# A mixture-of-experts kernel: the expert with the most early tokens is run last, SP's counts are fetched ahead of the slots, and W2's low parts are cut beside the last pairs

## The chip, the core and the metric

The kernel runs on one core of one Trainium2 chip. The metric is device time in microseconds (us), smaller is better.

## What is computed

One layer of a small language-model tower for 16 sequences of 128 tokens, 256 features: embedding with layer norm, causal attention (16 heads, 4 key/value heads), and a mixture of 8 experts of which every token uses two. Cut to its core:

```python
emb = W_word[x] + W_pos + W_seg[seg];  h = norm(emb) * gamma + beta
h = h + attention(layernorm(h))        # rotary, normalised q and k, softmax
xf = layernorm(h)                      # 2048 tokens x 256
scores = xf @ W_gate + b_gate
val, idx = top_k(scores, 2)
for e in range(8):                     # each token through its two experts
    y_e = relu(xf @ W1[e] + b1[e]) @ W2[e] + b2[e]
h = h + sum over the two chosen e of val_e * y_e
```

## The kernel before

The sequences are taken as eight pairs. For each pair the embedding, attention and routing run as a software pipeline written out by hand: every engine has its own program, and semaphores order them. VectorE (DVE) walks `for i in range(-2, PAIRS + 7)`; in iteration i it works on the embedding of pair i+1, the attention inputs of pair i (`squared_norms`, `rotate_keys`, `norms`, `stage_queries`, `rotate_queries`), the attention outputs of pair i-2 (`normalise_outputs`, `residual`, `expert_statistics`), the routing of pair i-3 (`expert_means`, `route`) and the places of pair i-4 (`places`). An engine executes its instructions strictly in the order of its program, so a step that waits holds up all behind it.

`route(p)` finds each token's two experts. TensorE's `before(p)` counts, for every token, how many earlier tokens chose the same expert, and `places(p)` turns that into a row of the DRAM table `x_rows`, in which each expert has a region. POOL's `scatter(p, a)` then writes the tokens' rows there, four indirect DMAs a pair.

When all pairs are routed, TensorE sums the tokens of each expert, and DVE works out a table (12 steps counted by `table_steps`): every expert gets as many tiles of 128 rows as it needs, tiles are numbered through in the experts' order, and `slot_row` and `slot_col` say for each of 39 slots which rows and which expert it takes. Slots past the last tile work on padding. `write_padding` fills the rest of each expert's last tile, by eight DMAs from SP and ACT. `ring_wait` (three more steps, `ring_steps`) holds how many slots must have been sent before a token's first and second visit can be read: the first visit is to the one of its two experts that comes earlier, so no first visit is in the last expert's slots.

A slot loads 128 rows (SP, L344, four buffers), transposes them (TensorE, L752), splits them into a high and a low part (ACT `xT_hi`, DVE `xT_lo`, L1314), multiplies with W1 of its expert in three products a half (`up`), adds the bias (DVE L1335), works out where the results go (`to_row`, DVE L1338), transposes, splits and multiplies with W2 (`down`), adds the second bias (DVE L1355) and is sent by POOL to `y_rows` in DRAM (L470). SP's load of slot s waits for the transposes and the `to_row` of slot s-4. The column of W1 and W2 and the row of a slot are fetched from SBUF into a register of the engine that uses them.

After its slot loads SP fetches the eight values of `ring_wait` (L367), waits for the slots sent, reads the first visits (four DMAs of 512 KB, L378) and then the second visits (eight of 256 KB, L381). DVE adds them with the gates in `mix` (L1362), 16 + 16 instructions, and ACT writes the output in eight DMAs.

The expert weights are split into a high and a low part too. ACT rounds the high parts piece by piece in iterations 1 to 8 (`high_weights`); DVE subtracts them (`low_weights`, L1011), W1's four pieces in iterations 7 to 10 ahead of `embedding_scaled`, W2's four after the table. TensorE's first `up` waits for W1's, its first `down` for W2's.

TensorE's program holds products on a `blank` tile (`zeros`, L681) that only keep it busy where it would have nothing to do.

Of the kernel before, what the change touches and what calls it, by code (L numbers as in the profile page):

```python
# [16 lines left out]
P = 128  # L17
# [22 lines left out]
ROUTE_STEPS, CHOSEN_STEPS, TABLE_STEPS, RING_STEPS, SWAP_STEPS = 9, 2, 12, 3, 6  # L40
# [6 lines left out]
AHEAD = 3  # L47

# [32 lines left out]
def attention_moe_program(nc, x_idx, seg_idx, w_word, w_pos, w_seg, gamma, beta, w_qkv, w_proj,  # L81
# [4 lines left out]
    with ExitStack() as ctx:  # L86
# [85 lines left out]
        ends = sb("ends", [P, EXPERTS])  # L172
        slot_e = sb("slot_e", [P, SLOTS])
# [64 lines left out]
        to_row_ready, ring_steps, swap_steps = sem("to_row_ready"), sem("ring_steps"), sem("swap_steps")  # L238
        slot_sent = sems("slot_sent", YBUF)
# [64 lines left out]
        def _(sp):  # L304
# [177 lines left out]
        def _(pe):  # L482
# [97 lines left out]
            def before(p):  # L580
# [6 lines left out]
                if live(p + 2):  # L587
# [4 lines left out]
                nc.tensor.matmul(o, cb[:, B_ONES:B_ONES + P], seen.rearrange("p a e -> p (a e)"),  # L592
                                 start=False, stop=True).then_inc(before_ready, 1)
# [212 lines left out]
        def _(act):  # L806
# [183 lines left out]
        def _(dve):  # L990
# [221 lines left out]

            for i in range(-2, PAIRS + 7):
# [6 lines left out]
                if 0 <= i - 7 < PIECES:  # L1220
                    low_weights(w1_f, i - 7, i - 6)
# [41 lines left out]
            V.tensor_reduce(tiles[:], over[:], AX_X, ALU.add).then_inc(table_steps, 1)  # L1263

            tri = cf[:, C_TRI:C_TRI + EXPERTS * EXPERTS].rearrange("p (a b) -> p a b", a=EXPERTS)
            dve.wait_ge(table_steps, 2)
            V.tensor_tensor(before_e[:], bc(tiles[:], EXPERTS, 1), tri, ALU.mult).then_inc(table_steps, 1)
            dve.wait_ge(table_steps, 3)
            V.tensor_reduce(ends[:], before_e[:], AX_X, ALU.add).then_inc(table_steps, 1)

            dve.wait_ge(table_steps, 4)
            V.tensor_tensor(past[:], bc(slots, EXPERTS, 2), bc(ends[:], SLOTS, 1), ALU.is_ge).then_inc(table_steps, 1)
            dve.wait_ge(table_steps, 5)
# [3 lines left out]
            dve.wait_ge(table_steps, 7)  # L1277
# [20 lines left out]
            for c in range(PIECES):  # L1298
                low_weights(w2_f, c, PIECES + c + 1)
# [125 lines left out]
```

## Time and profile before

| | |
|---|---|
| three executions | 270.39, 274.8, 275.47 us, median 274.8 |
| the profiled execution | 270.21 us |
| its span | 268.4 us |
| busy in the span | PE 235.2, DVE 212.0, ACT 129.0, POOL 125.6 us |
| mean granted TensorE clock | 0.97 of full speed |

Times inside a profile count from the start of its span. An engine's busy share is an average over stages; the rows further down show single places. "Idle before" a row is the time in which its engine had nothing running, with what ended it. The pair stage lasts until about 158 us, the table and the landing of the scattered rows until 170, the slots until 248.6, and the rest is the mix and the output.

### The profile page before, as it was taken

Reading aid. Unit: us, or ns where it says so; the run is one execution under the profiler, and the core shown is the slowest. Engines: PE = TensorE matmul, PEld = TensorE weight load, DVE = VectorE, ACT = ScalarE, POOL = GpSimd, SP = SyncE. Lnnn points to the kernel's source line nnn. Section 1 sums busy time; section 2 is a strip of 40 time slices with the busy share of each in tenths; the row PEclk is TensorE's granted clock in tenths of the full one; section 3 lists DMA queues with packets and bytes.
Section 4 is the critical chain, followed back from the end, with each engine's and each line's share of the span. In section 5 each row is a group of like instructions: output and inputs, shape, how many; then the busy total and the mean of one; then the engine's idle time right before and its main releaser. Section 6 shows DMA issues by size and latency. Waiting matters only on the chain.

```text
span 268.4 us, 6012 instructions
## 1 busy us (share of the span) xinstructions
PE 235.2 (88%) x1474; PEld 159.4 (59%) x1482; DVE 212.0 (79%) x719; ACT 129.0 (48%) x263; POOL 125.6 (47%) x125
## 2 busy tenths in 40 slices
PE   7979979999999999999799899699999999999000
PEld 3433526464656465755456444499999999998000
DVE  2597768988999999959736779588788888888594
ACT  1022686888787968877663300234343333442000
POOL 4355565565668761606062573025445454545200
PEclk9999999999999999999999999999999999999855
DMA  6547555636943320201020237244445545541998
GB/s 202 189 155 197 167 105 141 163 75 182 313 77 98 46 75 4 79 0 60 22 79 7 74 115 201 79 118 110 131 126 151 130 111 124 156 130 45 281 364 302
DMA packets 28505, 34.79 MB, mean 130 GB/s; under 512 B 3828, under 2 KB 25977, under 8 KB 28220
## 3 DMA queue, kind: packets, MB, share of 16 engines
q1 hardware_dynamic: 17900, 18.83, 24.7%
q0 software_dynamic: 6576, 11.84, 16.6%
q10 hardware_dynamic: 4000, 3.77, 4.2%
q8 instruction: 14, 0.23, 0.4%
q14 instruction: 15, 0.12, 0.2%
HBM read 21.92 MB, written 13.42 MB: 132 GB/s over the span
## 4 chain that ended last, share of the span: by engine, by line
PE 37%; issue 26%; POOL 18%; DMA 8%; DVE 5%; ACT 3%; SPq 1%; DVEq 0%; POOLq 0%
POOL x_rows L441 10%; PE ps L488 6%; PE ps L489 6%; PE ps L490 6%; POOL h L387 5%; PE ps L664 4%; DMA qst<-x_rows 3%; POOL rstd L414 3%; PE ps L752 3%; DVE h L1362 3%; DMA prob<-y_rows 2%; PE ps L773 2%; PE ps L542 2%; PE ps L559 2%; DMA x_rows<-rows,dest 2%
## 5 line engine op out<-in xcount | busy, mean ns | idle before, releaser
L470 POOL DMA_INDIRECT y_rows<-yd,to_row x39 | 38.4, 984 | 48.2 <-DVE yd L1355 46.9
L441 POOL DMA_INDIRECT x_rows<-rows,dest x32 | 31.5, 983 | 32.2 <-DVE dest L1211 24.4
L830 ACT ACTIVATE prob<-ps,rn 128x512 f32<-128x512 f32 x64 | 38.7, 687 | 8.9 <-remote 8.2
L817 ACT ACTIVATE xT_hi<-ps 128x256 fp32r<-128x256 f32 x39 | 15.0, 385 | 40.9 <-PE ps L752 40.9
L681 PE MATMUL ps<-blank 128*128 128x512 f32 x64 | 32.5, 644 | 1.4 <-DVE blank L993 1.4
L488 PE MATMUL ps<-w_hi,xT_hi 128*128 x78 | 25.4, 326 | 0.6 <-ACT xT_hi L817 0.6
L488 PE MATMUL ps<-w_hi,yT_hi 128*128 x78 | 25.1, 322 | 0.1
L965 ACT ACTIVATE yT_hi<-ps 128x256 fp32r<-128x256 f32 x39 | 15.0, 386 | 21.1 <-PE ps L773 20.6
L1314 DVE TENSOR_TENSOR xT_lo<-ps,xT_hi 128x256 fp32r<-128x256 f32 x39 | 16.6, 425 | 10.7 <-ACT xT_hi L817 10.0
L414 POOL TENSOR_TENSOR rstd<-var_e,half 128x2 f32<-128x2 f32 x16 | 12.2, 764 | 27.3 <-DVE var_e L1022 27.2
L387 POOL DMA_INDIRECT h<-w_word,widx x16 | 21.9, 1369 | 6.6 <-issue 3.7
L664 PE MATMUL ps<-wq,xT 128*128 128x384 f32 x64 | 22.0, 487 | 0.8 <-ACT xT L817 0.8
L489 PE MATMUL ps<-w_lo,xT_hi 128*128 x78 | 22.0, 282 | 0.0
L490 PE MATMUL ps<-w_hi,xT_lo 128*128 x78 | 22.0, 282 | 0.0
L490 PE MATMUL ps<-w_hi,yT_lo 128*128 x78 | 22.0, 281 | 0.0
L489 PE MATMUL ps<-w_lo,yT_hi 128*128 x78 | 21.9, 281 | 0.0
L681 PEld LDWEIGHTS ps<-blank 128*128 128x128 f32 x64 | 12.2, 205 | 13.2 <-issue 11.5
L1017 DVE BATCH_NORM_STATS2 bn<-h 128x6 f32<-128x256 f32 x48 | 18.0, 417 | 0.4
L542 PE MATMUL ps<-qT,kT 32*128 32x512 f32 x128 | 18.3, 640 | 0.0
L1346 DVE SCALAR_TENSOR_TENSOR yT_lo<-ps,yT_hi 128x256 fp32r<-128x256 f32 x39 | 16.6, 424 | 1.4
L387 POOL DMA_INDIRECT h<-w_seg,sidx x10 | 16.3, 1626 | 3.0 <-issue 1.8
L752 PE MATMUL ps<-cf,qst 128*128 128x128 f32 x78 | 15.4, 279 | 2.3 <-DMA qst<-x_rows 2.2
(139 smaller groups left out, 559.9 us busy)
## 6 DMA issues: line engine op xcount, KB each, us to landing
qst<-x_rows SPq DMA_DIRECT2D x39, 129.0 KB, 2.4
w_lo<-w SPq DMA_DIRECT2D x4, 1024.0 KB, 5.7
biases<-b SPq DMA_DIRECT2D x2, 1024.0 KB, 7.2
prob<-y_rows SPq DMA_DIRECT2D x4, 512.0 KB, 5.7
later<-y_rows SPq DMA_DIRECT2D x8, 256.0 KB, 7.1
out<-h ACTq DMA_DIRECT2D x8, 256.0 KB, 3.1
h<-w_pos SPq DMA_DIRECT2D x2, 512.0 KB, 3.6
x_rows<-pad_rows SPq DMA_DIRECT2D x1, 903.0 KB, 13.7
```

Of the source, the lines that this page charges most:

```text
L387: nc.gpsimd.indirect_dma_start(out=h[:, t, :], out_offset=None, in_=table, in_offset=bass.IndirectOffsetOnAxis(ap=idx[:, t:t + 1], axis=0) ...
L414: nc.gpsimd.tensor_tensor(out_ap, in_ap, half[:, 0:2], ALU.pow).then_inc(done, 1)
L441: nc.gpsimd.indirect_dma_start(out=x_rows, out_offset=bass.IndirectOffsetOnAxis(ap=dest[:, t, k:k + 1], axis=0), in_=rows[:, t % (2 * RBUF ...
L470: nc.gpsimd.indirect_dma_start(out=y_rows, out_offset=bass.IndirectOffsetOnAxis(ap=to_row[:, t:t + 1], axis=0), in_=slot_y[:, n, :], in_of ...
L488: nc.tensor.matmul(out_ap, ah, bh, start=k == 0, stop=False)
L489: nc.tensor.matmul(out_ap, ah, bl, start=False, stop=False)
L490: last = nc.tensor.matmul(out_ap, al, bh, start=False, stop=k == n - 1)
L542: nc.tensor.matmul(bank(S_BANK + g), kT[r, a, :], qT[r, a, :], start=True, stop=False)
L664: last = nc.tensor.matmul(ps[:, QKV_BANK + a, 0:QKV], xT[:, k, a, :], wq[:, k, :], start=(k == 0), stop=(k == KC - 1))
L681: nc.tensor.matmul(bank(ZERO_BANK), blank[:, 0:P], blank[:], start=True, stop=True)
L752: last = nc.tensor.transpose(ps[:, SX + b, k * P:(k + 1) * P], slot_x[:, n, k * P:(k + 1) * P], ident)
L830: nc.scalar.activation(prob[:, a, g, :], bank(S_BANK + g), ACT.Exp, scale=rn[:, p % 2, c:c + 1]).then_inc(probs_ready[a], 1)
```

## The change

Four things are changed.

- The expert that has the most tokens in pairs 0 to 4 and the first tile of pair 5 is given the last tiles. TensorE counts them with one more product in `before(5)`, DVE copies the counts in `places(5)` and finds the expert in `last_expert` (six operations). The table grows from 12 to 20 steps, and `ring_wait` is worked out from two bounds, the tiles of all experts but the last and of all. Which of a token's two experts comes earlier now depends on the last expert too, so ACT works out a code for each slot with a Square of one column (`codes`), after four table steps of its own on DVE, and `to_row` compares that; it waits for `code_ready`. ACT's loop over slots, a loop of two slots before, is written out. The gates' swap takes 9 steps in place of 6.
- SP waits for `ring_steps` and fetches the eight counts between the first four slot loads and the loop over the others, in place of after all of them.
- In DVE's pair loop `low_weights` moves behind `places` (and `last_expert`), and takes two pieces an iteration: W1's in iterations 7 and 8, W2's in 9 and 10.
- W2's four pieces after the table are gone.

```diff
@@ SP
             for s in range(XBUF):
                 load_slot(first_rows[s], s)
+            sp.wait_ge(ring_steps, RING_STEPS)
+            sent = [sp.value_load(ring_wait[0:1, c:c + 1], min_val=16, max_val=16 * RINGS) for c in range(2 * YBUF)]
...
-            sp.wait_ge(ring_steps, RING_STEPS)
-            sent = [sp.value_load(ring_wait[0:1, c:c + 1], min_val=16, max_val=16 * RINGS) for c in range(2 * YBUF)]
@@ TensorE, before(p)
-                nc.tensor.matmul(o, cb[:, B_ONES:B_ONES + P], seen.rearrange("p a e -> p (a e)"),
-                                 start=False, stop=True).then_inc(before_ready, 1)
+                last = nc.tensor.matmul(o, cb[:, B_ONES:B_ONES + P], seen.rearrange("p a e -> p (a e)"),
+                                        start=False, stop=True)
+                if p == COUNTED:
+                    last = nc.tensor.matmul(ps[:, PLACE_BANK, 2 * EXPERTS:3 * EXPERTS], cb[:, B_ONES:B_ONES + P], seen[:, 0, :],
+                                            start=True, stop=True)
+                last.then_inc(before_ready, 1)
@@ ACT
+            def codes(s):
+
+                nc.scalar.activation(code[:, s:s + 1], slot_x[:, s % XBUF, D + 1:D + 2], ACT.Square,
+                                     bias=code_by[:, s:s + 1]).then_inc(code_ready, 1)
+
             for s in range(2):
                 rows_high(s, s, reused=False)
+            act.wait_ge(code_steps, 1)
             for s in range(2):
-                rows_high(s + 2, s)
-                hidden_high(s, s, reused=False)
-            whole = SLOTS - 2 - SLOTS % 2
-            with act.Fori(2, whole, 2) as s:
-                for b in range(2):
-                    rows_high(s + b + 2, b)
-                    hidden_high(s + b, b)
-            for s in range(whole, SLOTS):
+                codes(s)
+            for s in range(SLOTS):
                 if s + 2 < SLOTS:
                     rows_high(s + 2, s % 2)
-                hidden_high(s, s % 2)
+                hidden_high(s, s % 2, reused=s >= 2)
+                if s + 2 < SLOTS:
+                    codes(s + 2)
@@ DVE, places(p)
+                if p == COUNTED:
+                    V.tensor_copy(cnt_0[:], ps[:, PLACE_BANK, 2 * EXPERTS:3 * EXPERTS]).then_inc(last_steps, 1)
+                    dve.wait_ge(last_steps, 1)
@@ DVE
+            def last_expert():
+
+                V.max(big[:], cnt_0[:]).then_inc(last_steps, 1)
+                dve.wait_ge(last_steps, 2)
+                V.max_index(big_i[:], big[:], cnt_0[:]).then_inc(last_steps, 1)
+                dve.wait_ge(last_steps, 3)
+                V.tensor_copy(last_e[:], big_i[:, 0:1]).then_inc(last_steps, 1)
+                dve.wait_ge(last_steps, 4)
+                V.tensor_scalar(last_8[:], last_e[:], -float(EXPERTS), None, ALU.add).then_inc(last_steps, 1)
+                dve.wait_ge(last_steps, 5)
+                V.tensor_scalar(spare_0[:], last_8[:], -float(CAP), None, ALU.mult).then_inc(last_steps, 1)
+                V.tensor_scalar(not_last[:], cf[:, C_EID:C_EID + EXPERTS], last_e[:], None,
+                                ALU.not_equal).then_inc(last_steps, 1)
@@ DVE, pair loop
-                if 0 <= i - 7 < PIECES:
-                    low_weights(w1_f, i - 7, i - 6)
...
                 if live(i - 4):
                     places(i - 4)
+                if i - 4 == COUNTED:
+                    last_expert()
+                if i >= PAIRS - 1 and i - PAIRS + 1 < PIECES:
+                    for n in range(2 * (i - PAIRS + 1), 2 * (i - PAIRS + 2)):
+                        low_weights((w1_f, w2_f)[n // PIECES], n % PIECES, n + 1)
                 if live(i):
                     rotate_keys(i)
...
-            for c in range(PIECES):
-                low_weights(w2_f, c, PIECES + c + 1)
@@ DVE, slots
+                    dve.wait_ge(code_ready, m + 1)
-                    V.scalar_tensor_tensor(to_row[:, n:n + 1], slot_x[:, m % XBUF, D + 1:D + 2], slot_e[:, m:m + 1],
+                    V.scalar_tensor_tensor(to_row[:, n:n + 1], code[:, m:m + 1], code_0[:, m:m + 1],
                                            slot_x[:, m % XBUF, D:D + 1], ALU.not_equal, ALU.add).then_inc(to_row_ready, 1)
```

## Rows read from the trace of the kernel before

**Rows 1.** Busy us and instructions by engine, clock, DMA share, GB/s, of one stretch.

```profile
core 0: us, PE busy (x) PEld busy (x) DVE busy (x) ACT busy (x) POOL busy (x), PEclk, DMA share, GB/s
200.00:220.00 20.00, 20.00 (x169) 19.66 (x169) 17.15 (x52) 8.09 (x21) 10.10 (x11) 1.00 0.46 122
```

**Rows 2.** Timeline of VectorE, iterations 7 to 10; start and length in us.

```profile
118.02 1.22 DVE L1011 TENSOR_TENSOR w_lo<-w_lo,w_hi 128x1024 fp32r<-128x1024 f32 x1
120.27 0.82 DVE L1096 TENSOR_REDUCE ss<-sq 128x40 f32<-128x640 f32 x1 [1.04 <-ACT sq L869]
...
124.92 0.41 DVE L1125 TENSOR_TENSOR qst<-ps,rn 128x256 f32<-128x256 f32 x1
...
138.50 0.69 DVE L1152 TENSOR_TENSOR h<-h,ps 128x512 f32<-128x512 f32 x1 [4.03 <-PE ps L635]
...
147.42 0.69 DVE L1152 TENSOR_TENSOR h<-h,ps 128x512 f32<-128x512 f32 x1 [1.75 <-PE ps L635]
...
152.00 1.23 DVE L1011 TENSOR_TENSOR w_lo<-w_lo,w_hi 128x1024 fp32r<-128x1024 f32 x1
...
155.53 0.18 DVE L1172 TENSOR_TENSOR sco<-ps,bg 128x16 f32<-128x16 f32 x1 [1.56 <-PE ps L576]
...
158.26 0.17 DVE L1211 CAST dest<-destf 128x4 int32<-128x4 f32 x1
```

**Rows 3.** Timeline of TensorE, pair 7's query transposes and first scores.

```profile
126.56 1.09 PE L511 MATMUL ps<-cf,qst 128*128 128x128 f32 x8
...
128.87 1.14 PE L542 MATMUL ps<-qT,kT 32*128 32x512 f32 x8
```

**Rows 4.** Timeline of POOL, a scatter of pair 5 and the first of pair 6.

```profile
151.64 0.97 POOL L441 DMA_INDIRECT x_rows<-rows,dest  x1 [0.30 <-ACT rows L896]
154.25 0.96 POOL L441 DMA_INDIRECT x_rows<-rows,dest  x1 [1.63 <-DVE dest L1211]
```

**Rows 5.** The chain that ended last: start us, us, what.

```profile
163.16 4.52 DMA x_rows<-rows,dest
167.91 0.36 SPq L344
...
245.46 2.13 DMA y_rows<-yd,to_row
```

**Rows 6.** Timeline of VectorE between the table and slot 0.

```profile
163.40 4.63 DVE L1011 TENSOR_TENSOR w_lo<-w_lo,w_hi 128x1024 fp32r<-128x1024 f32 x4 [0.26 <-issue]
...
171.00 0.97 DVE L1314 TENSOR_TENSOR xT_lo<-ps,xT_hi 128x256 fp32r<-128x256 f32 x2 [1.78 <-ACT xT_hi L817]
```

**Rows 7.** Line L752: durations in ns, first and last start in us.

```profile
L752 PE MATMUL ps<-cf,qst x78: 270/272/329, 170.1 to 242.2; 128*128 128x128 f32 x78
```

**Rows 8.** Timeline of VectorE, the last slot output and the mixes.

```profile
248.13 0.42 DVE L1355 TENSOR_TENSOR yd<-ps,biases 128x256 f32<-128x256 f32 x1 [0.50 <-PE ps L490]
251.51 3.25 DVE L1362 SCALAR_TENSOR_TENSOR h<-prob,gates,h 128x256 f32<-128x256 f32 x8 [2.96 <-DMA prob<-y_rows]
255.37 3.26 DVE L1362 SCALAR_TENSOR_TENSOR h<-prob,gates,h 128x256 f32<-128x256 f32 x8 [0.60 <-DMA prob<-y_rows]
258.54 6.42 DVE L1362 SCALAR_TENSOR_TENSOR h<-later,gates,h 128x256 f32<-128x256 f32 x16
```

**Rows 9.** Timeline of SP's DMA issues in the tail: first and second visits.

```profile
247.67 2.09 SPq L378 DMA_DIRECT2D prob<-y_rows  x4
250.54 5.87 SPq L381 DMA_DIRECT2D later<-y_rows  x8
```

**Rows 10.** Line L367, SP's fetches of the counts: ns, first and last start.

```profile
L367 SPq TENSOR_LOAD <-ring_wait x8: 264/266/625, 238.7 to 243.0; - x8
```

**Rows 11.** Line L378, the first visits' DMAs, from issue to landing.

```profile
DMA to landing us min/median/max: 3.7/5.7/7.5
```

**Rows 12.** Waits of SP, 168 to 174.4: us in total, times, longest.

```profile
SPq L349 <- DVE to_row L1338: 2.7, 1, 2.7
```

**Rows 13.** Timeline of SP, slot 4's load.

```profile
173.55 0.33 SPq L344 DMA_DIRECT2D qst<-x_rows  x1
```

**Rows 14.** Timeline of ScalarE, one slot's high part.

```profile
240.69 0.38 ACT L817 ACTIVATE xT_hi<-ps 128x256 fp32r<-128x256 f32 x1 [0.56 <-PE ps L752]
```

More of the change, by code:

```diff
@@ L47 @@
 AHEAD = 3
+COUNTED = 5
 C_ID, C_COS, C_SIN = 0, 128, 144
@@ L172, in attention_moe_program @@
         ends = sb("ends", [P, EXPERTS])
+        big = sb("big", [P, EXPERTS])
+        cnt_0 = sb("cnt_0", [P, EXPERTS])
+        not_last = sb("not_last", [P, EXPERTS])
+        all_tiles = sb("all_tiles", [P, EXPERTS])
+        spare_0 = sb("spare_0", [P, 1])
+        big_i = sb("big_i", [P, EXPERTS], U32)
+        last_e = sb("last_e", [P, 1])
+        last_8 = sb("last_8", [P, 1])
+        bounds = sb("bounds", [P, 2])
+        tiles_l = sb("tiles_l", [P, 1])
+        spare = sb("spare", [P, SLOTS])
+        spare_by = sb("spare_by", [P, 1])
+        code_by = sb("code_by", [P, SLOTS])
+        code_0 = sb("code_0", [P, SLOTS])
+        code = sb("code", [P, SLOTS])
+        turn_of = sb("turn_of", [P, SEQS, TOPK])
         slot_e = sb("slot_e", [P, SLOTS])
@@ L1262, in _ @@
             dve.wait_ge(table_steps, 1)
-            V.tensor_reduce(tiles[:], over[:], AX_X, ALU.add).then_inc(table_steps, 1)
+            V.tensor_reduce(all_tiles[:], over[:], AX_X, ALU.add).then_inc(table_steps, 1)
+            dve.wait_ge(table_steps, 2)
+            dve.wait_ge(last_steps, LAST_STEPS)
+            V.tensor_tensor(tiles[:], all_tiles[:], not_last[:], ALU.mult).then_inc(table_steps, 1)
+            V.tensor_reduce(bounds[:, 1:2], all_tiles[:], AX_X, ALU.add).then_inc(table_steps, 1)
@@ L1265, in _ @@
             tri = cf[:, C_TRI:C_TRI + EXPERTS * EXPERTS].rearrange("p (a b) -> p a b", a=EXPERTS)
-            dve.wait_ge(table_steps, 2)
+            dve.wait_ge(table_steps, 3)
             V.tensor_tensor(before_e[:], bc(tiles[:], EXPERTS, 1), tri, ALU.mult).then_inc(table_steps, 1)
-            dve.wait_ge(table_steps, 3)
+            dve.wait_ge(table_steps, 5)
             V.tensor_reduce(ends[:], before_e[:], AX_X, ALU.add).then_inc(table_steps, 1)
-            dve.wait_ge(table_steps, 4)
+            V.tensor_scalar(spare[:], slots, bounds[:, 1:2], None, ALU.is_ge).then_inc(table_steps, 1)
@@ L1272, in _ @@
+            dve.wait_ge(table_steps, 6)
             V.tensor_tensor(past[:], bc(slots, EXPERTS, 2), bc(ends[:], SLOTS, 1), ALU.is_ge).then_inc(table_steps, 1)
-            dve.wait_ge(table_steps, 5)
+            V.tensor_copy(bounds[:, 0:1], ends[:, EXPERTS - 1:EXPERTS]).then_inc(table_steps, 1)
+            dve.wait_ge(table_steps, 8)
             V.tensor_reduce(slot_e[:], past[:], AX_X, ALU.add).then_inc(table_steps, 1)
             V.tensor_tensor(past_n[:], past[:], bc(tiles[:], SLOTS, 1), ALU.mult).then_inc(table_steps, 1)
-            dve.wait_ge(table_steps, 7)
+            dve.wait_ge(table_steps, 10)
@@ L1278, in _ @@
+            V.tensor_tensor(tiles_l[:], bounds[:, 0:1], bounds[:, 1:2], ALU.subtract).then_inc(table_steps, 1)
+            dve.wait_ge(table_steps, 11)
             V.tensor_reduce(slot_0[:], past_n[:], AX_X, ALU.add).then_inc(table_steps, 1)
-            dve.wait_ge(table_steps, 8)
+            V.scalar_tensor_tensor(slot_e[:], past[:, :, EXPERTS - 1], last_8[:], slot_e[:], ALU.mult,
+                                   ALU.add).then_inc(table_steps, 1)
+            dve.wait_ge(table_steps, 14)
@@ new lines, in _ @@
+            dve.wait_ge(table_steps, 16)
+            V.scalar_tensor_tensor(slot_r[:], slot_0[:], float(P), slot_r[:], ALU.mult, ALU.add).then_inc(table_steps, 1)
+            dve.wait_ge(table_steps, 19)
+            V.scalar_tensor_tensor(slot_row[:], spare[:], spare_by[:], slot_r[:], ALU.mult,
+                                   ALU.add).then_inc(table_steps, 1)
+            V.tensor_scalar(code_by[:], slot_e[:], last_e[:], -0.5, ALU.add, ALU.mult).then_inc(code_steps, 1)
+            V.tensor_scalar(code_0[:], slot_e[:], last_e[:], 0.5, ALU.subtract, ALU.mult).then_inc(code_steps, 1)
@@ L1288, in _ @@
+            dve.wait_ge(code_steps, 2)
+            V.tensor_tensor(code_0[:], code_0[:], code_0[:], ALU.mult).then_inc(code_steps, 1)
+            dve.wait_ge(code_steps, 3)
+            V.tensor_tensor(code_0[:], code_0[:], past[:, :, EXPERTS - 1], ALU.subtract).then_inc(code_steps, 1)
             dve.wait_ge(table_steps, TABLE_STEPS)
-            V.tensor_tensor(ring_over[:], bc(ends[:, EXPERTS - 2:EXPERTS], RINGS * YBUF, 2),
+            dve.wait_ge(code_steps, CODE_STEPS)
+            V.tensor_tensor(ring_over[:], bc(bounds[:], RINGS * YBUF, 2),
```

24 lines of the change are left out of this document (15 added, 9 removed).

## Prediction, made before the changed kernel was run

> **What bounds the kernel now.** I read the busy time by stretches first, then each engine's timeline in three places, since a share over the whole span averages stages with different limits. Between 200 and 220 us TensorE is busy 20.00 of 20 us [rows 1]; ahead of the slots part of its work only keeps it busy (the `blank` products), so its share says little there.
>
> Stretch one, pair 7 and the routing of the last pairs (118 to 163 us). VectorE runs its program in order. It idles 1.04 us ahead of `squared_norms(7)`, waiting for ScalarE, then nowhere until the output normalisation of pair 6, and 1.75 us ahead of `residual(7)` [rows 2]. TensorE's query transposes of pair 7 start at 126.56 [rows 3]. The end of the stretch is set by POOL: its last eight scatters, pair 6's four and pair 7's four, run back to back from 154.25, one every 1.27 us, to the last at 163.16 [rows 4, 5].
>
> Stretch two, the start of the slots. The chain of waits goes from that last scatter through 4.52 us of DMA to SP's first slot load at 167.91 [rows 5]. VectorE finishes the table and the ring's counts ahead of 163.40, then runs the four W2 low parts (4.63 us) and the swaps, and idles 1.78 us before slot 0 [rows 6]. So the W2 low parts are hidden behind the DMA already.
>
> Stretch three, slots and tail. The slots' transposes start from 170.1 to 242.2, so a slot takes TensorE (242.2 - 170.1) / 38 = 1.9 us [rows 7]. After the last slot output, at 248.13 + 0.42 = 248.55, VectorE waits 2.96 us for the first visits, mixes eight tokens' tiles, waits 0.60 more, and then runs 24 mixes without a break [rows 8]. The first visits are asked for only at 247.67, once slot 35, sent at 245.46, has landed [rows 5, 9].
>
> **The change part by part.** *The last expert.* Counting the reference's own inputs, the eight experts get 344, 24, 1923, 24, 91, 1357, 280 and 53 tokens: 3, 1, 16, 1, 1, 11, 3 and 1 tiles, 37 in all, and expert 2 leads in the first five pairs too. Today the first visits wait for the 36 tiles ahead of expert 7's one. With expert 2 last they wait for 21, which were sent long before SP has finished its slot loads. SP's eight fetches of the counts start from 238.7 to 243.0, right behind its last slot load [rows 10]; they now stand ahead of the slots, so the four first-visit DMAs start at 238.7: 2.1 us to issue and a landing of 3.7 to 7.5 us [rows 9, 11], all in by 238.7 + 2.1 + 7.5 = 248.3, before VectorE is free at 248.55. Both waits of the mix go: 2.96 + 0.60 = 3.56 us, less about 0.1 for the next instruction, is **3.45 us gained**. What could be late next is the second visits. They start once slot 36 has landed, 250.54 as now at the latest [rows 9], and are needed at 248.65 + 2 x 3.25 = 255.15; 4.6 us is more than the 3.7 that the first visit's DMA took at twice their size. From the last mix (258.54 + 6.42 = 264.96) to the span's end there are 3.44 us of output, kept as they are.
>
> *The low parts.* Before, one W1 piece stood in each of the iterations 7 to 10, ahead of the squares; now two pieces stand in each, behind `places`. Two cost 2.3 us (four took 4.63). In iteration 7 the removed piece (118.02) lay ahead of the 1.04 us wait for ScalarE, so removing it gives nothing, and the two new ones push `rotate_keys(7)`, `norms(7)` and `stage_queries(7)` by 2.3 us. TensorE's query transposes start 1.2 us after the queries are staged now (126.56 against 124.92 + 0.41), so they slip 1.1 us. The rotation of the queries, two instructions of VectorE further on, slips the full 2.3 (from 127.3 to 129.6), and with its 0.7 us pair 7's scores start at 130.35 in place of 128.87. From there TensorE is **1.5 us late**, and with it pair 6's `y`, the projections and pair 4's places. Iteration 8's two pieces fit in the 4.03 us in which VectorE waits for the projection.
>
> Iteration 9 decides. `dest(5)` ends at 147.42 - 1.75 = 145.67 now; less 1.1 for the old piece, plus TensorE's 1.5, 0.5 of waiting for its product and 0.2 for the copy of the counts it ends at 146.7. `last_expert` adds six small operations, 1.1 us by the routing's own pitch of about 0.2 us for a dependent one, and the two W2 pieces 2.3 us: `residual(7)` starts at 150.1 in place of 147.42, **2.7 us late**. Behind it are queued pair 7's statistics, POOL's power, the means, ScalarE's rows and both last routings. In iteration 10 `dest(6)` ends at 155.53 - 1.56 = 153.97 now and at 156.0 then (plus 2.7, less 1.1 for the old piece, plus 0.5 of waiting), and two pieces more end at 158.3, just when the gate product of pair 7 (155.53 now, 2.7 later) arrives: no further loss. On POOL pair 6's scatters start at 156.3, and pair 7's, whose destinations come at 158.26 + 0.17 + 2.75 (in the shadow of pair 6's scatters today), at 161.5, so the last one starts at 161.5 + 3.9 = 165.4, 2.2 late. The padding writes, which share the DMA queues with it, start with the counts, 2.7 late. The slots' rows therefore land between 2.2 and 2.8 later; I take **2.6**.
>
> The freed 4.63 us after the table are worth nothing, since the rows land later anyway. The table grows by some twelve small operations, 1.2 us; ring counts end near 163.1 + 2.7 + 1.2 = 167.0, ahead of slot loads near 170.5, so this is at nothing. SP fetches four row numbers, 0.6 us each, after the table and before it loads; the table ends by about 163 + 2.7 + 0.5, so SP is done by 168.6, with 1.7 us of cover left.
>
> *SP's fetches.* Eight fetches started 238.7 to 243.0, 0.6 us each, 4.8 in all [rows 10]. Where they go now, SP waited 2.7 us for slot 0's `to_row` ahead of slot 4's load at 173.55 [rows 12, 13], so that load is 2.1 late. A later slot costs SP a fetch of 0.6 and an issue of 0.4 or so, TensorE 1.9, so SP catches up, but what TensorE has lost by then stays lost; between slots 4 and 5 it had some idle time for a late DMA already, which the delay fills. I take **1.4**; the bounds are 0 and 2.1.
>
> *ScalarE and VectorE in the slots.* Each slot gains one Square of 128x1 on ScalarE, which no row shows. From below nothing, from above the 0.38 us of the 128x256 activation; ScalarE idles 0.56 us ahead of `xT_hi` in a slot [rows 14], so I take nothing. VectorE's new wait stands ahead of `to_row`; behind it are `yT_lo`, the outputs and POOL's sends. The code is made two slots earlier than it is used, so it costs nothing. If that cover failed by 0.1 us a slot, 39 slots would cost 3.9. ScalarE's loop becomes straight code, like VectorE's; it is off the path.
>
> **A rule weighed against the rows.** The moved pieces now run beside POOL's scatters. The row of 152.00 did so with the scatter of 151.64: 1.23 us, as the piece of 118.02 beside no scatter took 1.22, and the scatter took 0.97, as the one of 154.25 beside no piece took 0.96 [rows 2, 4]. So I charge nothing. The Trainium skill, SBUF — State Buffer, "SBUF: two separate sides", says that a VectorE operation with two SBUF inputs and a GpSimd operation that reads SBUF hold a shared port in turn, the loser waiting whole. By that, two scatters beside each pair of pieces would hold VectorE up some 1.9 us in iterations 9 and 10 each; that is rival D.
>
> **Sum.** +2.6 + 1.4 - 3.45 = +0.55, so about +0.6. The profiled execution took 270.2 (span 268.4), giving 270.8. The three others ran from 270.39 to 275.47, median 274.8, which is 4.6 above it, so for a median I say 274.8 + 0.6 = **275.4 us**.
>
> **Rivals.**
> A, the forecast, +0.6: 0.52.
> B, the front delay stays in VectorE's gaps (its 1.75 and 1.56 us of idle time speak for it, the full iterations 7 and 9 against) and SP's fetches stay hidden: -3.45 + 0 to 1, some 272. 0.18.
> C, the other side: the per-slot code. ScalarE's Square plus its two waits exceed the 0.56 us that are free, xT_hi comes late and TensorE, with no idle time, follows. It decides from 0.6 us on; at 0.7 it is 0.14 x 39 = 5.5, 281. Against it: the nearest activation, 256 times as wide, takes 0.38. 0.09.
> D, pieces and scatters exclude each other: 2 x 1.9, 279.2. Against it: the pair of rows above. 0.05.
> E, the new order does nothing, because the first visits still wait (y_rows of some early slot, or DMA engines shared with the last sends): the tail stays, +4.0, 278.8. 0.08.
> F, the second visits or the memory side become the tail's bound: gain 1 to 2, +2.5, 277.3. 0.08.
>
> Range: from B's 272 less the 4.6 by which the profiled execution lies under the median, about 267.5, to D and E, 279.5. A measurement here can tell about 2% from no change, 5.5 us. Only B and an unforeseen gain reach -5.5, only C surely reaches +5.5, with part of D and E. Faster 0.10, within 2% 0.77, slower 0.13.
>
> **What would show it.** `residual(7)` near 150.1 (below 148: no front delay); last scatter near 165.4; first slot load near 170.5; slot 4's load over 7 us after slot 0's, 5.6 now; transposes still 1.9 apart in the slots; first visits issued within 1 us of SP's last slot load; no wait between the slot outputs and the 32 mixes. The forecast is wrong if the slots' pitch grows, or if a wait of over 1 us stays ahead of the mixes.

## The result and the profile after

| | before | after |
|---|---|---|
| median of 6 executions, us | 273.23 (270.39 to 275.47) | 275.62 (275.30 to 277.16) |
| profiled execution, us | 270.21 | 276.43 |
| its span, us | 268.4 | 274.5 |
| mean granted TensorE clock of the span | 0.970 | 0.945 |

After over before is 1.0152, with a 95% interval of 1.0108 to 1.0196: slower by 1.5%, inside the 2% that were called the same. The medians hold every execution, while a ratio leaves out those well above the fastest of their kernel, so that a ratio can lie above the quotient of its medians. The prediction said 275.4. The clock lines of the two profiles (tenths of full speed, slices of a fortieth of the span), before and then after:

```profile
PEclk9999999999999999999999999999999999999855
```

```profile
PEclk9856999999999999999999999979999999999955
```

This is the first thing to see: after, slices 2 to 4 and 27 are not at full clock. In the profiled execution before, the clock was full until the tail. To compare the two spans I cut both at the same five events:

| stretch, us | before | after | differs | forecast |
|---|---|---|---|---|
| start to `squared_norms(7)` | 120.27 | 124.65 | +4.38 | 0 |
| to the last scatter | 42.89 | 45.29 | +2.40 | +2.2 |
| to the first slot load | 4.75 | 5.19 | +0.44 | +0.4 |
| to the last slot's transposes | 74.3 | 75.9 | +1.6 | +1.4 |
| to the end of the last slot output | 6.35 | 7.97 | +1.62 | 0 |
| to the span's end | 19.85 | 15.53 | -4.32 | -3.45 |

So the forecast of +0.6 stands against +1.7 behind the first stretch, and against +6.1 with it. The four places one by one.

**The start.** Nothing of the diff acts before VectorE's piece of 118.02 [rows 2], and the fall comes a hundred microseconds earlier. The busy time by stretches of the kernel after:

```profile
core 0: us, PE busy (x) PEld busy (x) DVE busy (x) ACT busy (x) POOL busy (x), PEclk, DMA share, GB/s
8.00:12.00 4.00, 4.00 (x14) 1.90 (x14) 2.00 (x7) 0.00 (x0) 0.09 (x1) 1.00 0.40 119
12.00:16.00 4.00, 4.00 (x9) 1.83 (x8) 3.50 (x12) 0.06 (x1) 2.83 (x4) 0.54 0.63 215
16.00:20.00 4.00, 3.73 (x8) 1.54 (x7) 3.67 (x14) 1.27 (x3) 1.78 (x2) 0.50 0.52 152
20.00:24.00 4.00, 3.50 (x6) 2.00 (x7) 0.71 (x2) 0.36 (x1) 3.37 (x3) 0.50 0.86 264
```

One product of the first pair, from TensorE's timeline after:

```profile
20.50 5.46 PE L686 MATMUL ps<-wq,xT 128*128 128x384 f32 x8 [0.78 <-ACT xT L839]
```

The same product in the kernel before:

```profile
18.75 2.82 PE L664 MATMUL ps<-wq,xT 128*128 128x384 f32 x8 [0.78 <-ACT xT L817]
```

From 12 to 24 us TensorE ran at the lower level, 1.2 GHz, though it was busy 4.00 of the 4 us before and after the fall; the product took 5.46 us for 2.82. By its end the kernel after is 4.4 us late (20.50 + 5.46 = 25.96 against 21.57), the whole of the first row of the table. It is not the change's: a2_fetch_late below, which has the same program up to the slots, kept its clock there and reaches `squared_norms(7)` at 120.07, while d1_before_blanks, which up to there is the kernel before, fell to 0.54 between 12 and 16 us. The experiments brought 79 more executions of the kernel before, from 268.93 to 277.82 us: those with a mean clock of 0.968 to 0.971 took 268.9 to 271.2, those with 0.93 to 0.94 took 274.8 to 277.8. They have no traces, so where each lost its clock is not shown. A straight line through the 79, 438.95 - 173.81 x clock, leaves only 0.72 us. By this line the six executions of the kernel after lie 1.53 us (standard error 0.18) above the kernel before *at equal clock*, close to what the lower rows of the table add up to, 1.74. I use both measures below. The second has a weakness: clock that a change itself costs, as in the first slots, is taken out with the rest.

**Pairs 7 to the last scatter.** Timeline of VectorE after:

```profile
124.65 0.82 DVE L1120 TENSOR_REDUCE ss<-sq 128x40 f32<-128x640 f32 x1 [2.17 <-ACT sq L891]
...
126.11 2.36 DVE L1035 TENSOR_TENSOR w_lo<-w_lo,w_hi 128x1024 fp32r<-128x1024 f32 x2
...
144.36 0.69 DVE L1176 TENSOR_TENSOR h<-h,ps 128x512 f32<-128x512 f32 x1 [2.42 <-PE ps L657]
...
150.98 0.16 DVE L1242 MAX8 big<-cnt 128x8 f32<-128x8 f32 x1
...
152.03 2.35 DVE L1035 TENSOR_TENSOR w_lo<-w_lo,w_hi 128x1024 fp32r<-128x1024 f32 x2
154.30 0.68 DVE L1176 TENSOR_TENSOR h<-h,ps 128x512 f32<-128x512 f32 x1
```

The wait for ScalarE grew from 1.04 to 2.17 us [rows 2], so the removed piece gave nothing. Iteration 8 still waits 2.42 us behind its two pieces. `last_expert` (which starts with the MAX8) and the pieces fill iteration 9, whose wait of 1.75 us is gone, and `residual(7)` starts 29.65 us after the squares, 27.15 before: +2.50. POOL's scatters after:

```profile
158.51 0.96 POOL L459 DMA_INDIRECT x_rows<-rows,dest  x1 [0.30 <-ACT rows L918]
160.36 1.69 POOL L459 DMA_INDIRECT x_rows<-rows,dest  x1 [0.89 <-DVE dest L1238]
...
166.15 0.96 POOL L459 DMA_INDIRECT x_rows<-rows,dest  x1 [0.30 <-issue]
...
169.94 0.99 POOL L459 DMA_INDIRECT x_rows<-rows,dest  x1 [0.30 <-issue]
```

VectorE has pair 7's destinations at:

```profile
165.18 0.17 DVE L1238 CAST dest<-destf 128x4 int32<-128x4 f32 x1
```

The scatter of 160.36, pair 6's first, ran beside two low parts (159.99 to 162.35) and took 1.69 us, not 0.96. Pair 7's first, at 166.15, is queued behind it: its destinations were ready at 165.35, and a scatter that only waits for them starts 0.28 us later (160.36 after 159.91 + 0.17), so at 165.63. By this estimate 0.5 us of the 2.40 is the one long scatter.

**The slots.** SP's timeline after at slot 4's load:

```profile
183.00 0.34 SPq L363 DMA_DIRECT2D qst<-x_rows  x1
```

SP's wait ahead of its first load (us in total, times, longest):

```profile
SPq L374 <- DMA x_rows<-rows,dest: 1.8, 1, 1.8
```

TensorE's timeline after, the transposes of slots 0 to 4:

```profile
177.32 0.89 PE L774 MATMUL ps<-cf,qst 128*128 128x128 f32 x4 [1.96 <-DMA qst<-x_rows]
179.80 0.63 PE L774 MATMUL ps<-cf,qst 128*128 128x128 f32 x2
181.93 0.63 PE L774 MATMUL ps<-cf,qst 128*128 128x128 f32 x2
185.10 0.44 PE L774 MATMUL ps<-cf,qst 128*128 128x128 f32 x2 [0.67 <-DMA qst<-x_rows]
```

All transposes of the slots, as in [rows 7]:

```profile
L774 PE MATMUL ps<-cf,qst x78: 270/272/417, 177.3 to 251.0; 128*128 128x128 f32 x78
```

SP had fetched the table with 1.8 us to spare (forecast 1.7). Slot 4 is loaded 183.00 - 175.13 = 7.87 us after slot 0, 5.64 before [rows 5, 13]. Yet TensorE waited only 0.67 us for it, because it was late itself: these transposes take 0.63 us, not 0.38, at the lower clock.

**The tail.** VectorE's timeline after:

```profile
255.56 0.42 DVE L1423 TENSOR_TENSOR yd<-ps,biases 128x256 f32<-128x256 f32 x1 [0.87 <-DMA y_rows<-yd,to_row]
...
257.60 0.42 DVE L1423 TENSOR_TENSOR yd<-ps,biases 128x256 f32<-128x256 f32 x1 [1.28 <-PE ps L508]
258.55 0.42 DVE L1423 TENSOR_TENSOR yd<-ps,biases 128x256 f32<-128x256 f32 x1 [0.53 <-DMA y_rows<-yd,to_row]
258.89 6.41 DVE L1430 SCALAR_TENSOR_TENSOR h<-prob,gates,h 128x256 f32<-128x256 f32 x16
265.23 6.41 DVE L1430 SCALAR_TENSOR_TENSOR h<-later,gates,h 128x256 f32<-128x256 f32 x16
```

SP's timeline after, the last slot loads and the first visits:

```profile
245.23 2.18 SPq L363 DMA_DIRECT2D qst<-x_rows  x2
247.59 2.19 SPq L396 DMA_DIRECT2D prob<-y_rows  x4
```

The first visits' DMAs after, from issue to landing:

```profile
DMA to landing us min/median/max: 4.9/7.3/9.6
```

The first visits are asked for 0.2 us behind the last slot load, and the 32 mixes run without the waits of [rows 8]. The new thing is above them: the last outputs wait twice for an earlier send (`y_rows<-yd,to_row`) to leave its buffer. The first visits land in up to 9.6 us, 3.7 to 7.5 before [rows 11], and the sends, 3.3 us in the median, in up to 6.0; the DMA engines are busy 0.80 to 1.05 of the time between 248 and 256 us. The last first visit, issued at 249.3, is in by 249.3 + 9.6 = 258.9, just when it is needed.

### The profile page after: what moved, and what is told of

The parts are those of the page before. It is cut to its first block, busy times and chain, and to the rows that moved or that the text cites. A ratio compares the mean times of both kernels' runs of the same rounds, so it can differ in the third digit from the quotient of the medians.

```text
span 274.5 us, 5958 instructions
## 1 busy us (share of the span) xinstructions
PE 242.3 (88%) x1475; PEld 163.7 (60%) x1483; DVE 218.9 (80%) x742; ACT 136.1 (50%) x302; POOL 128.4 (47%) x125
## 3 DMA queue, kind: packets, MB, share of 16 engines
q0 software_dynamic: 6576, 11.84, 16.1%
## 4 chain that ended last, share of the span: by engine, by line
PE 59%; issue 10%; DVE 10%; DMA 6%; POOL 5%; ACT 4%; SPq 2%; another core or an unknown queue 1%; DVEq 0%; POOLq 0%; ACTq 0%
PE ps L686 9%; PE ps L506 6%; PE ps L507 5%; PE ps L508 5%; POOL x_rows L459 5%; PE ps L577 4%; PE ps L562 4%; DVE h L1430 4%; PE ps L560 4%; PE ps L657 4%; PE ps L703 3%; PE ps L774 3%; PE ps L516 3%; PE ps L795 2%; DMA y_rows<-yd,to_row 2%
## 5 line engine op out<-in xcount | busy, mean ns | idle before, releaser
L459 POOL DMA_INDIRECT x_rows<-rows,dest x32 | 34.1, 1064 | 29.5 <-DVE dest L1238 16.4
L506 PE MATMUL ps<-w_hi,xT_hi 128*128 x78 | 26.0, 334 | 0.7 <-DVE xT_lo L1381 0.7
L686 PE MATMUL ps<-wq,xT 128*128 128x384 f32 x64 | 24.7, 533 | 0.8 <-ACT xT L839 0.8
L1402 DVE TENSOR_TENSOR y<-ps,biases 128x256 f32<-128x256 f32 x39 | 16.6, 424 | 3.2 <-PE ps L508 2.2
L1423 DVE TENSOR_TENSOR yd<-ps,biases 128x256 f32<-128x256 f32 x39 | 16.6, 424 | 2.7 <-DMA y_rows<-yd,to_row 1.4
```

What stands on the lines that cost most here:

```text
L459: nc.gpsimd.indirect_dma_start(out=x_rows, out_offset=bass.IndirectOffsetOnAxis(ap=dest[:, t, k:k + 1], axis=0), in_=rows[:, t % (2 * RBUF ...
L506: nc.tensor.matmul(out_ap, ah, bh, start=k == 0, stop=False)
L686: last = nc.tensor.matmul(ps[:, QKV_BANK + a, 0:QKV], xT[:, k, a, :], wq[:, k, :], start=(k == 0), stop=(k == KC - 1))
```

## The experiments

One execution of each is profiled, the others timed beside the kernel before on the same chip. *Slots* runs from the first slot load to the last slot's transposes (the start of the second), *outputs* from there to the end of the last output, *end* to the span's end; *equal clock* is the mean distance from the line above.

| run | median us (n), before | ratio (95%) | equal clock | slots | outputs | end |
|---|---|---|---|---|---|---|
| before | | | 0 | 74.3 | 6.4 | 19.9 |
| after | 275.62 (6), 273.23 | 1.0152 (1.0108 to 1.0196) | +1.5 | 75.9 | 8.0 | 15.5 |
| a1_lows_back | 273.94 (10), 276.12 | 1.0005 (0.9938 to 1.0073) | -1.3 | 76.5 | 7.9 | 15.4 |
| a2_fetch_late | 275.33 (10), 276.12 | 1.0069 (1.0013 to 1.0126) | +2.4 | 75.6 | 6.5 | 18.8 |
| a3_lows_only | 275.87 (10), 276.12 | 1.0170 (1.0093 to 1.0247) | +2.2 | 75.2 | 6.3 | 19.8 |
| a4_fetch_early_only | 274.45 (10), 276.12 | 1.0009 (0.9938 to 1.0081) | +1.3 | 77.1 | 6.4 | 20.2 |
| c1_after_again | 276.08 (10), 275.50 | 1.0054 (0.9983 to 1.0126) | +2.2 | 77.2 | 8.0 | 16.1 |
| c2_two_more_blanks | 278.84 (4), 275.50 | 1.0186 (1.0042 to 1.0329) | +4.1 | 79.7 | 8.0 | 15.7 |
| c3_pieces_in_gaps | 273.75 (10), 275.50 | 1.0033 (0.9964 to 1.0103) | -1.6 | 76.3 | 8.4 | 15.3 |
| c4_gaps_and_blanks | 270.29 (4), 275.50 | 0.9866 (0.9725 to 1.0008) | -2.3 | 74.0 | 7.9 | 15.3 |
| d1_before_blanks | 272.18 (12), 272.66 | 1.0007 (0.9953 to 1.0062) | -0.5 | 73.7 | 6.3 | 19.8 |
| d2_after_split_blanks | 273.60 (6), 272.66 | 1.0117 (1.0030 to 1.0203) | 0.0 | 74.2 | 8.0 | 15.3 |
| d3_visits_in_two_halves | 268.94 (12), 272.66 | 0.9954 (0.9908 to 1.0000) | -2.5 | 75.5 | 6.5 | 16.4 |
| d4_gaps_and_blanks_again | 270.73 (12), 272.66 | 1.0010 (0.9962 to 1.0057) | -1.5 | 74.2 | 8.1 | 15.3 |

The standard errors of *equal clock* are 0.15 to 0.34 for most, 0.45 to 0.58 for c1_after_again, a4_fetch_early_only and c2_two_more_blanks. The kernel before itself lies 0.1 us above the line beside the a runs, 0.4 above it beside the c runs and 0.3 under it beside the d runs, so differences between these groups are uncertain by some 0.5 us.

### Undoing or doing one part

**The low parts where they were**, the rest of the change kept:

```diff
+                if 0 <= i - 7 < PIECES:
+                    low_weights(w1_f, i - 7, i - 6)
...
-                if i >= PAIRS - 1 and i - PAIRS + 1 < PIECES:
-                    for n in range(2 * (i - PAIRS + 1), 2 * (i - PAIRS + 2)):
-                        low_weights((w1_f, w2_f)[n // PIECES], n % PIECES, n + 1)
...
+            for c in range(PIECES):
+                low_weights(w2_f, c, PIECES + c + 1)
```

> The changed kernel with W1's and W2's low parts back where they were (one W1 piece in iterations 7 to 10, W2's four after the ring counts). Theory 1 (two moved pieces an iteration and the last-expert search delay the end of the routing by 2.8 us): from pair 7's squares to SP's first slot load 47.9 us instead of 50.5, about 2.5 us less than the changed kernel, less what DVE lacks after the grown table: W2's 4.6 us end near slot 0, so 1 to 2 us of it may come back as a late first xT_lo. Rival (the pieces cost nothing, the loss is elsewhere): same as the changed kernel, 275.6. Clock theory: an execution whose clock is halved between 12 and 26 us lies 4.4 us above one in which it is not, whatever the kernel; so I compare stretches of the traces that begin after 30 us.

VectorE's squares and POOL's last scatter in this run:

```profile
123.74 0.82 DVE L1120 TENSOR_REDUCE ss<-sq 128x40 f32<-128x640 f32 x1 [1.04 <-ACT sq L891]
166.56 0.98 POOL L459 DMA_INDIRECT x_rows<-rows,dest  x1 [0.30 <-issue]
```

The last scatter comes 42.82 us after the squares, as in the kernel before (42.89), against 45.29. So without the moved pieces there is no front delay, although `last_expert` is there, and the W2 pieces behind the table cost nothing there. At equal clock the run lies 2.9 us under after; 2.5 at most were expected.

**SP's fetches back behind the slot loads**, the rest kept:

```diff
-            sp.wait_ge(ring_steps, RING_STEPS)
-            sent = [sp.value_load(ring_wait[0:1, c:c + 1], min_val=16, max_val=16 * RINGS) for c in range(2 * YBUF)]
...
+            sp.wait_ge(ring_steps, RING_STEPS)
+            sent = [sp.value_load(ring_wait[0:1, c:c + 1], min_val=16, max_val=16 * RINGS) for c in range(2 * YBUF)]
```

> The changed kernel with SP's eight fetches back behind the slot loads. Theory: slot 4's load comes about 2.1 us earlier after slot 0's (5.6 us instead of 7.7), the slots end 1.4 us earlier; the first visits are asked for 4.8 us later, near slot 36's end, all in by about slot end + 2 us, so the mix waits 1 to 3 us: total between -0.5 and +2 against the changed kernel. Rival (the fetches are hidden): slots unchanged, total +1 to +3.

Slot 4 is loaded 6.21 us after slot 0. The first visits go out at 248.26, though slots ran ahead; the second visits then come late. VectorE of this run:

```profile
251.55 0.42 DVE L1423 TENSOR_TENSOR yd<-ps,biases 128x256 f32<-128x256 f32 x1 [0.37 <-PE ps L508]
252.55 0.43 DVE L1423 TENSOR_TENSOR yd<-ps,biases 128x256 f32<-128x256 f32 x1 [0.57 <-PE ps L508]
...
262.12 3.33 DVE L1430 SCALAR_TENSOR_TENSOR h<-later,gates,h 128x256 f32<-128x256 f32 x8 [1.01 <-DMA later<-y_rows]
265.88 1.67 DVE L1430 SCALAR_TENSOR_TENSOR h<-later,gates,h 128x256 f32<-128x256 f32 x4 [0.43 <-DMA later<-y_rows]
```

No output waits for a send here, and *outputs* is back at 6.5. The early fetches are worth 3.3 us in *end* and cost 1.5 in *outputs*. *Slots* is only 0.3 shorter than after, not 1.4: the clock was low in the first slots here too.

**Only the low parts moved**, on the kernel before (the first diff, turned round):

> The kernel before with only the low parts moved (two an iteration behind places). Theory: no last-expert search and no copy of counts, so residual(7) is 2.7 - 1.3 = 1.4 us later after pair 7's squares, the last scatter some 1.4 to 2 later, slots and tail unchanged: +1.5 to +2.5 us. Rival (the pieces fit into VectorE's gaps): 0. Rival (W2's pieces after the table were on the path): -1 to -2.

The last scatter comes 44.38 us after the squares, +1.5; the other 0.9 of after's 2.40 comes with `last_expert` and the copy of the counts, which cost nothing where the pieces are back (a1_lows_back). The tail is that of before, *slots* is 0.9 longer with a low clock in the first slots, and the run is the clearest loss of the four: moving the pieces brings nothing anywhere.

**Only the fetches moved**, on the kernel before (the second diff, turned round):

> The kernel before with only SP's fetches moved ahead of slot 4's load. The first visits still wait for slot 35, so nothing can be gained: theory +1.4 us (0 to 2.1), all of it between slot 0's and slot 6's transposes. Rival (hidden): 0.

Slot 4's load is 7.85 us after slot 0's, *slots* 77.1. Without the new order of experts the early fetches free nothing: *end* is 20.2. In this run TensorE idled 3.08 us ahead of slot 0, and the lower clock followed. The next runs ask whether the one brings the other.

### The clock in the first slots

**The changed kernel once more**, unchanged, as a control.

> The changed kernel, unchanged, beside many executions of the kernel before. Work theory: at equal clock it is 0.6 to 1.3 us above the kernel before. Sampling theory: the 1.5% of the first comparison came from three of the six executions of the kernel before that kept full clock; with more of them the ratio falls to 1.00 to 1.01.

The ratio is 1.0054 where it had been 1.0152, with other shares of low clock among both kernels' executions; its interval reaches below 1. Of the 1.5%, the part that repeats is the 1.5 to 2.2 us at equal clock.

**Two more blank products** ahead of slot 0:

```diff
-            zeros(12)
+            zeros(14)
```

> The changed kernel with 14 blank products in place of 12 ahead of the slots (1.76 us more, into a wait of 1.96 us for slot 0's rows). Clock theory: TensorE's wait ahead of slot 0 shrinks to about 0.2 us, the granted clock stays full in the first slots, slots 1 to 2 us shorter: 273.5 to 275. Rival (the idle time ahead of slot 0 has nothing to do with the clock): drop of the clock near 180 as before, total unchanged or up to 0.5 more.

It removed the drop at slot 0 and made the kernel slower, where 273.5 to 275 us were expected. TensorE's timeline of this run:

```profile
177.57 0.44 PE L774 MATMUL ps<-cf,qst 128*128 128x128 f32 x2 [1.00 <-DMA qst<-x_rows]
...
187.18 0.69 PE L774 MATMUL ps<-cf,qst 128*128 128x128 f32 x2 [3.73 <-DMA qst<-x_rows]
```

Its busy time by stretches (columns as above; the clock is the third value from the end):

```profile
180.00:185.00 5.00, 3.44 (x27) 3.09 (x26) 3.58 (x11) 1.79 (x6) 0.18 (x1) 1.00 0.11 30
185.00:190.00 5.00, 2.83 (x13) 2.83 (x14) 0.97 (x3) 0.78 (x3) 0.82 (x1) 0.58 0.30 81
190.00:195.00 5.00, 5.00 (x34) 5.00 (x34) 3.40 (x10) 1.73 (x6) 1.06 (x2) 0.74 0.27 75
```

At full clock TensorE is done with slots 0 to 3 and waits 3.73 us for slot 4, whose load is behind SP's eight fetches (7.86 us after slot 0's), and the low clock comes after that wait. In the changed kernel the slow first slots had covered the late load.

**The low parts in VectorE's real gaps**, fetches split four and four around the slot loads: one W1 piece ahead of pair 7's squares, three behind `places(4)`, W2's behind the ring counts, `last_expert` one iteration later.

```diff
+            sp.wait_ge(ring_steps, RING_STEPS)
+            sent = [sp.value_load(ring_wait[0:1, c:c + 1], min_val=16, max_val=16 * RINGS) for c in range(YBUF)]
...
+            sent += [sp.value_load(ring_wait[0:1, c:c + 1], min_val=16, max_val=16 * RINGS) for c in range(YBUF, 2 * YBUF)]
...
+                if i == PAIRS - 1:
+                    low_weights(w1_f, 0, 1)
...
-                if i - 4 == COUNTED:
+                if i == PAIRS:
+                    for c in range(1, PIECES):
+                        low_weights(w1_f, c, c + 1)
+                if i - 4 == COUNTED + 1:
                     last_expert()
-                if i >= PAIRS - 1 and i - PAIRS + 1 < PIECES:
-                    for n in range(2 * (i - PAIRS + 1), 2 * (i - PAIRS + 2)):
-                        low_weights((w1_f, w2_f)[n // PIECES], n % PIECES, n + 1)
...
+            for c in range(PIECES):
+                low_weights(w2_f, c, PIECES + c + 1)
```

> The changed kernel with W1's first piece ahead of pair 7's squares, the other three behind places(4), last_expert behind places(6), W2's pieces after the ring counts, and SP's fetches split: four ahead of the wait for the scattered rows, four behind the first slot loads. Theory: nothing is left on VectorE's path, last scatter 42.3 us after pair 7's squares (before 42.9, changed 45.3); slot 4's load 5.6 us after slot 0's in place of 7.7; tail as changed: 3 to 4.5 us below the changed kernel, 271 to 272.5, about 1% under the kernel before. Rival (tail contention eats it): no better than 274.

The last scatter comes 42.60 us after the squares, all of its delay won back. The first slot load does not get all of it: it comes 49.0 us after the squares, 50.5 in after and 47.6 in the kernel before; SP waited 0.5 us for the rows, which took longer to land than in either. With slot 0's rows earlier than in after, TensorE idled 3.08 us ahead of them and *slots* was 76.3; the median missed the 271 to 272.5 that were expected.

**The same with zeros(14)**:

> The same with 14 blank products. Clock theory: one drop fewer, a further 1 to 2 us: 269.5 to 271.5. Rival: same as without them.

TensorE idled 0.72 us, the clock stayed full in the slots, and *slots* is 74.0: 2.3 us less than without the two blanks.

### Which of these carries, and the tail

**Two more blanks on the kernel before**, nothing else:

> The kernel before with 14 blank products in place of 12. Its profiled execution kept full clock with 1.66 us of idle time ahead of slot 0, and most of its executions lie 4 to 6 us above that one, with a lower mean clock. Clock theory: the drop in the first slots goes, the median falls by 1 to 3 us, ratio 0.99 to 1.00. Rival (the loss is only at the start of the program): no change.

The expected 1 to 3 us did not come: 0.5 us less by the medians, none that can be told. Nothing shows that the kernel before needs them.

**The change with split fetches and zeros(14)**, its low parts left in place:

> The changed kernel with 14 blank products and SP's fetches split, four ahead of the wait for the rows; the low parts stay as the change has them. With all eight behind the first loads and 14 blank products TensorE waited 3.73 us for slot 4's rows and the clock fell after it. Theory (the fetches make that wait): slot 4's load 5.6 to 6.2 us after slot 0's in place of 7.9, no wait of over 1 us, no drop in the slots; 272 to 274, that is 5 us below the kernel that differs only in the fetches, and 2.5 us above the one with the pieces in the gaps. Rival (the blank products themselves do the harm): 277 or more.

SP's timeline of this run from slot 4's load on:

```profile
180.59 1.67 SPq L363 DMA_DIRECT2D qst<-x_rows  x2
```

TensorE's transposes of slots 0 to 4:

```profile
177.13 0.90 PE L775 MATMUL ps<-cf,qst 128*128 128x128 f32 x4 [0.72 <-DMA qst<-x_rows]
179.57 0.41 PE L775 MATMUL ps<-cf,qst 128*128 128x128 f32 x2
...
183.04 0.41 PE L775 MATMUL ps<-cf,qst 128*128 128x128 f32 x2
```

Against c2_two_more_blanks only four fetches are gone from ahead of slot 4, and with them the wait of 3.73 us; the median is 5.2 us lower, 4.1 at equal clock. Its *slots*, 74.2, are those of before. What still parts it from d4_gaps_and_blanks_again is the front delay.

**The first visits in two halves**: c4_gaps_and_blanks, with the third and fourth DMA held until the last slot but one is through VectorE.

```diff
+                if c == VISIT_DMAS // 2:
+                    sp.wait_ge(slot_out_ready, SLOTS - 1)
```

> The version with the pieces in the gaps, split fetches and 14 blank products, with the third and fourth first-visit DMA held until slot 37's output is written to SBUF. Theory (the first visits fill the DMA engines and hold back the sends, so that the last slot outputs wait 0.7 to 0.9 us three times): those waits shrink, the slots end 1 to 2 us earlier, and the held DMAs land before the ninth mix: 0.5 to 1.5 us gained. Rival: the mix waits for the held half, 0 to +2.

VectorE's timeline of this run:

```profile
249.23 0.42 DVE L1431 TENSOR_TENSOR yd<-ps,biases 128x256 f32<-128x256 f32 x1 [0.36 <-PE ps L511]
250.25 0.42 DVE L1431 TENSOR_TENSOR yd<-ps,biases 128x256 f32<-128x256 f32 x1 [0.60 <-PE ps L511]
250.59 6.41 DVE L1438 SCALAR_TENSOR_TENSOR h<-prob,gates,h 128x256 f32<-128x256 f32 x16
256.92 6.41 DVE L1438 SCALAR_TENSOR_TENSOR h<-later,gates,h 128x256 f32<-128x256 f32 x16
```

Its first visits, from issue to landing:

```profile
DMA to landing us min/median/max: 3.5/4.4/4.6
```

**c4_gaps_and_blanks once more**, beside it:

> The version with the pieces in the gaps, split fetches and 14 blank products once more, for its interval: 269 to 272, 1.3 to 2% below the kernel before.

VectorE's timeline of this run:

```profile
250.78 0.42 DVE L1429 TENSOR_TENSOR yd<-ps,biases 128x256 f32<-128x256 f32 x1 [0.73 <-DMA y_rows<-yd,to_row]
...
252.82 0.42 DVE L1429 TENSOR_TENSOR yd<-ps,biases 128x256 f32<-128x256 f32 x1 [1.29 <-PE ps L509]
253.99 0.42 DVE L1429 TENSOR_TENSOR yd<-ps,biases 128x256 f32<-128x256 f32 x1 [0.74 <-DMA y_rows<-yd,to_row]
```

One wait on SP is all that parts these two. With it the two waits for sends go, *outputs* falls from 8.1 to 6.5, the visits land in 4.6 us at most, the sends in 5.0 where they took up to 6.9, and the mixes still don't wait. That shows the cause: four DMAs of 512 KB asked for at once delay the last sends, whose buffers the last outputs need. *End* gives 1.1 back; the medians differ by 1.8, 1.1 at equal clock. This is the best version: 268.94 against 272.66 for the kernel before, 1.4% by the medians, but with a ratio of 0.9954 (0.9908 to 1.0000), whose interval ends at 1. The version without the wait fell short of what was expected of it: 0.7% by the medians, and by its ratio of 1.0010 it can't be told from the kernel before. In d2, d3 and d4 SP waits for no rows ahead of its first slot load, which comes 5.67 to 5.89 us behind the last scatter and right behind the four fetches, so by the 4.52 us of landing in [rows 5] there may be about 1 us left in them. No run tried that.

## Why the prediction came out

275.4 was forecast and 275.62 measured, and that they are so near is luck. The median before was 274.8 when the forecast was made; over all six it is 273.2. From there the change added 2.4 us, not 0.6, and at equal clock 1.5.

**Front delay, "I take 2.6": right in its mechanism, with one cost missed.** 2.84 measured; the last scatter +2.40 against 2.2, `residual(7)` +2.5 against 2.7, iteration 10 without a further loss as said. a1_lows_back, a3_lows_only and c3_pieces_in_gaps show that it is the moved pieces. But "So I charge nothing" for pieces beside scatters was wrong: about 0.5 us of the 2.40 is the scatter that took 1.69 us, and without it the last scatter would have been 1.9 late. The 0.44 between scatter and first load, against 0.4, proves little: that stretch took 4.75 to 6.17 us in the runs without fetches in it.

**SP's fetches, "I take 1.4": near in the number, not shown in the cause.** Slot 4's load was 2.2 us late (2.1 forecast) and *slots* grew by 1.6. But four runs without eight fetches ahead of slot 4 and with a low clock in the first slots (a2_fetch_late, a3_lows_only, d3_visits_in_two_halves, c3_pieces_in_gaps) have 75.2 to 76.3, and the runs with four and a full clock have 74.0 to 74.2. The low clock without the eight fetches goes with 0.9 to 2.0 us of *slots*, both together with 1.6 to 2.9 (after, a1_lows_back, a4_fetch_early_only, c1_after_again). Taking the fetches out of after gave 0.3. So most of after's 1.6 can be the clock, which the forecast did not have. And with a full clock at slot 0 the fetches cost more than the upper bound of 2.1: *slots* of c2_two_more_blanks is 5.4 longer, with the low clock behind its wait.

**The tail, "3.45 us gained": the term that was wrong.** *End* fell by 4.32, more than forecast: 3.56 from the two waits, as worked out, and most of the rest behind the last mix, where the output took 2.86 us, not 3.44. But 1.62 was given back ahead of the mixes, so the net is 2.70. The step that failed is the claim about what could be late next: it looked at the second visits, and not at the sends that share the DMA engines with the first visits. The landing of "3.7 to 7.5", taken over from a time when all slots but the last few were sent, became 4.9 to 9.6. Rival E named these shared engines, but had the loss at the visits; it fell on the sends.

**The start, not in the sum: +4.38 in the profiled execution.** Programs of both kernels show it. It is within the 4.6 us by which the profiled execution before lay under the median, which the forecast added without knowing what it was.

**The rivals.** B (no front delay) falls with a3_lows_only. C (per-slot code) falls: in the profile after, the Square of 128x1 takes 0.29 us, the slots' pitch from slot 4 on is 1.9 us as before, and `to_row` waits for nothing new. E falls with the 32 mixes that don't wait. F, a tail bound by the memory side, came nearest to what happened: the net gain of 2.70 lies between its 1 to 2 and the 3.45. D is half true. The pieces took 2.35 and 2.36 us for two beside scatters, and 2.36 in a1_lows_back with all scatters done, so VectorE was not held; but the scatter of 160.36, which began while a piece was running, took 1.69 us in place of 0.96. The Trainium skill, SBUF — State Buffer, "SBUF: two separate sides", says that of a VectorE operation with two SBUF inputs and a GpSimd operation that reads SBUF the one that starts first has the shared port for its whole length, and the other waits. The scatter of 160.36 agrees: the piece that held it began at 159.99 and ended some 1.2 us later. The rows that the forecast weighed had it the other way round, a scatter at 151.64 and the piece at 152.00 [rows 2, 4], and there neither took longer, which the rule would not give.

## What to carry to other kernels

When a transfer is moved earlier, look at what shares its DMA engines at its new time, not only at who waits for it; here a hold on half of it kept most of the gain and took the cost away. Before low parts or any filler is put in a gap, name the gap's wait: the 4.03 us gap could take three pieces for nothing (c3_pieces_in_gaps), the four iterations could not take two each. And read the granted clock of both profiles before their spans are subtracted: 4.4 of 6.1 us here were not the change's.

## What the runs showed of the chip that I had not expected

TensorE's granted clock decides more of this kernel's spread than any part of the change. It fell at two places. At the start it fell to 0.50 with TensorE busy 4.00 of 4 us before it, in some executions and not in others: `squared_norms(7)` comes at 124.65 in after and at 122.26 in c1_after_again, the same kernel. At the first slots it fell after TensorE had waited for slot 0's rows: 1.96 us in after, 2.23 in c1_after_again, 2.25 in a2_fetch_late, 2.49 in a1_lows_back, 2.55 in a3_lows_only, 3.08 in a4_fetch_early_only and c3_pieces_in_gaps. It stayed full there after 1.66 us in the kernel before, 1.00 in c2_two_more_blanks, 0.82 in d4_gaps_and_blanks_again, 0.72 in c4_gaps_and_blanks and d2_after_split_blanks, and 0.16 in d1_before_blanks. The order isn't clean: d3_visits_in_two_halves waited 0.77 us there, and

```profile
170.00:175.00 5.00, 3.29 (x19) 2.63 (x18) 2.78 (x12) 1.51 (x5) 0.00 (x0) 0.88 0.34 95
175.00:180.00 5.00, 5.00 (x36) 5.00 (x36) 3.75 (x12) 2.24 (x8) 0.25 (x1) 0.78 0.30 81
```

its clock still fell. What starts the fall, at either place, stays open; the runs show only that fewer idle microseconds there went with a full clock in most of them, and that two blank products are a cheap way to them once no late load is hidden behind.
